# A vision tower with S4 and experts on one core: inputs laid out on the host, image groups staged into the attention loop

**Profiler page.** The page is one execution under the profiler, slowest core; times in us unless marked ns, Lnnn a source line. Parts: engine busy times, 40 slices in busy tenths (PEclk is TensorE's granted clock), DMA queues, the critical chain, the costliest instruction groups (busy, mean ns, idle before and its releaser), DMA issues.

```text
span 329.4 us, 4808 instructions
## 1 busy us (share of the span) xinstructions
PE 216.6 (66%) x1692; PEld 134.7 (41%) x1692; DVE 218.4 (66%) x587; ACT 115.6 (35%) x234; POOL 145.6 (44%) x145
## 2 busy tenths in 40 slices
PE   0443999575488959998699999986065202898500
PEld 0330566331224434694464444465064202576400
DVE  0351479995979996956988765798995800079920
ACT  1220273035256745512359556550332200232000
POOL 7700007219214464722513591183372577027772
PEclk9999999755589997977879999997555555799955
DMA  8999400000000000001000074960400011600000
GB/s 184 232 240 266 153 2 1 2 0 1 0 2 0 4 0 2 2 2 38 14 1 2 0 93 42 172 124 2 63 4 1 25 53 35 171 3 10 17 20 10
DMA packets 21376, 16.43 MB, mean 50 GB/s; under 512 B 17458, under 2 KB 19531, under 8 KB 20584
## 3 DMA queue, kind: packets, MB, share of 16 engines
q1 hardware_dynamic: 17732, 13.68, 20.3%
q0 software_dynamic: 1920, 1.54, 1.8%
q10 hardware_dynamic: 1702, 0.92, 1.4%
HBM read 11.71 MB, written 4.77 MB: 50 GB/s over the span
## 4 chain that ended last, share of the span: by engine, by line
PE 31%; DVE 29%; issue 13%; DMA 10%; POOL 10%; ACT 4%; POOLq 1%; ACTq 0%; DVEq 0%; SPq 0%
DMA wp<-in_L_tok_Wp 9%; PE ps L1258 4%; DVE bst L734 3%; POOL expert_slots L500 3%; POOL out L514 3%; PE ps L1400 3%; PE ps L1388 2%; PE ps L1365 2%; PE ps L1226 2%; DVE rv L1045 2%; DVE lsqd L744 2%; PE ps L1270 2%; PE ps L1411 2%; POOL lrs L410 2%; PE ps L1422 2%
## 5 line engine op out<-in xcount | busy, mean ns | idle before, releaser
L403 POOL TENSOR_TENSOR uu<-hh,lmean 65x512 f32<-65x512 f32 x14 | 14.8, 1055 | 80.3 <-DVE lmean L737 73.4
L417 POOL TENSOR_TENSOR rx<-rxt,rc 128x512 f32<-128x512 f32 x16 | 17.4, 1088 | 44.8 <-DVE rc L915 43.2
L514 POOL DMA_INDIRECT out<-rv x24 | 23.1, 961 | 21.1 <-DVE rv L1191 15.0
L410 POOL TENSOR_TENSOR lrs<-lvs,expo 65x8 f32<-65x8 f32 (+1 forms) x15 | 27.6, 1841 | 6.9 <-DVE lvs L746 6.9
L1215 PE MATMUL ps<-c_sb,rv 128*128 128x128 f32 x96 | 16.4, 337 | 13.8 <-DVE rv L772 10.1
L289 ACT COPY rxt<-ps 128x512 f32<-128x512 f32 x15 | 15.1, 1124 | 25.7 <-PE ps L1215 25.7
L500 POOL DMA_INDIRECT expert_slots<-rx,ixs x16 | 15.9, 995 | 13.8 <-DVE ixs L1169 9.3
L1215 PEld LDWEIGHTS ps<-c_sb,rv 128*128 128x128 f32 x96 | 14.3, 176 | 17.2 <-issue 16.6
L1226 PE MATMUL ps<-rxt,wp 128*64 128x512 f32 x48 | 14.8, 756 | 9.4 <-DMA wp<-in_L_tok_Wp 9.4
L1528 PE MATMUL ps<-c_sb 128*128 128x256 f32 x36 | 10.1, 444 | 15.9 <-DMA expert_slots<-rx,ixs 15.9
L1198 DVE TENSOR_SCALAR rz<-ps 128x336 f32<-128x336 f32 x8 | 4.0, 501 | 24.3 <-PE ps L1599 24.3
(11 more groups left out here) (243 smaller groups left out, 560.4 us busy)
## 6 DMA issues: line engine op xcount, KB each, us to landing
rx<-in_x SPq DMA_DIRECT2D x6, 1024.0 KB, 19.8
expert_slots<-rv SPq DMA_DIRECT2D x4, 341.2 KB, 20.3
kernel_windows<-kx SPq DMA_DIRECT2D x1, 1024.0 KB, 12.4
rxt<-kernel_windows SPq DMA_DIRECT2D x1, 1024.0 KB
rv<-expert_slots SPq DMA_DIRECT2D x3, 341.2 KB, 5.4
rx<-in_L_ffn_w SPq DMA_DIRECT2D x1, 512.0 KB
rxt<-in_L_ffn_w SPq DMA_DIRECT2D x1, 512.0 KB
out<-hh SPq DMA_DIRECT2D x1, 512.0 KB, 5.2
```

The source lines that it names most:

```text
L410: po.tensor_tensor(lrs[:, v, 0], lvs[:, v, 0], expo[0:L, 0:GB * n], ALU.pow).then_inc(ln_pow, 1)
L417: po.tensor_tensor(pp[p % 2].rearrange("p (h j) -> p h j", h=NH), sx[p % 3].rearrange("p (h j) -> p h j", h=NH), rc[:, p % 3].unsqueeze(2) ...
L514: po.indirect_dma_start(out=tokens_out, out_offset=bass.IndirectOffsetOnAxis(ap=row, axis=0), in_=xb[0:SP, k, D:2 * D], in_offset=None, bo ...
```

**Timings so far.**

- median of 3 runs: 335.15 us (333.09 to 336.99)
- the profiled execution, its own time: 331.6 us
- its span in the profile: 329.4 us
- busy, share of the span: PE, VectorE (DVE), ScalarE (ACT), GpSimd (POOL): 66%, 66%, 35%, 44%
- mean granted TensorE clock: 0.808
- granted clock from 70 to 90 us, from 100 to 120 us: 0.50, 1.00
- the chain that ended last, largest shares: PE 31%, DVE 29%, issue 13%, DMA 10%

**Task.**

```python
patches = x.reshape(b, C, NP, P, NP, P)
patches = patches.transpose(0, 2, 4, 1, 3, 5).reshape(b, NP * NP, C * P * P)
embedded = jnp.einsum('bnk,kd->bnd', patches, Wp) + bp
pos = jax.nn.relu(xy @ W1 + b1) @ W2 + b2
h = embedded + pos                      # b = 32, 64 tokens; a class token is put in front
...
# attention, 8 heads of 64, on _layernorm(h); the class token is row 0
scores = jnp.einsum('bihe,bjhe->bhij', q, k) / jnp.sqrt(e)      # masked: j < i only
out = jnp.einsum('bhij,bjhe->bihe', softmax(scores), v).reshape(b, t, h * e) @ Wu + bu
...
# S4, 64 features x 64 states, l = 65
g = (2.0 / step)[:, None] * ((1.0 - omega) / (1.0 + omega))[None, :]
r = 1.0 / (g[:, :, None] - lam[None, None, :])
k00 = jnp.einsum('hn,hln->hl', a0 * b0, r)                      # and k01, k10, k11
```

**Patch.** The host lays the inputs out: images as patches in four groups of eight images with the contraction on the partitions, weights in rows as the chip holds them, and the small S4, batch-norm and token parameters in two packed tables. The kernel has no patch re-ordering, transposes or copies left. `embed` takes one group of eight images; groups 0 and 1 go before the pair loop, groups 2 and 3 inside it, at pairs 1 and 4, with their token add, norm and transposes. The S4 coefficients are computed on VectorE while the images load, the table's outer product and shift move from GpSimd and VectorE to 32 small ScalarE activations, and three of the eight reciprocals go before the loop. GpSimd's zeroing of expert weights is gone, since those come packed with zeros, and the slots of the routed experts are blanked with eight transfers of three rows a partition instead of four of six. TensorE multiplies constants (`keep_warm`) between the first steps.

```diff
+        xg = [r.rearrange("p (k n) -> p k n", k=KT) for r in (rx[:, 0:3072], rx[:, 3072:6144], rx[:, 6144:9216], rxt[:, 0:3072])]
...
-                src = t["x"][16 * (c // CH):16 * (c // CH) + 16, c % CH].rearrange("b (g y) x -> b g (y x)", g=NG)
-                if c >= NX:
-                    sp.wait_ge(xr_ok, 2 * (c - NX + 1))
-                q = 2048 * (c % NX)
-                sp.dma_start(rx[:, q:q + 2048], src).then_inc(x_in[c], 16)
+            sp.dma_start(s4[:, :], t["s4"]).then_inc(s4_in, 16)
+            sp.dma_start(tok[:, :], t["tok"]).then_inc(tok_in, 16)
+            for g in range(G):
+                sp.dma_start(xg[g], t["x"][g]).then_inc(x_in[g], 16)
             sp.dma_start(cl[:, :], t["cl"]).then_inc(cl_in, 16)
...
-            sp.dma_start(wra[0:D, :], t["L0_ffn_Wr"]).then_inc(ffn_in, 16)
-            sp.dma_start(wra[D:L, :], t["L0_ffn_br"].unsqueeze(0)).then_inc(ffn_in, 16)
-            sp.dma_start(bof[:, :], t["L0_ffn_bo"]).then_inc(ffn_in, 16)
+            sp.dma_start(wra[:, :], t["wr"]).then_inc(ffn_in, 16)
+            sp.dma_start(bof[:, :], t["bo"]).then_inc(ffn_in, 16)
             sp.wait_ge(kk_done, 1)
-            sp.dma_start(w1r[0:D, :, :], t["L0_ffn_W1"].rearrange("e d h -> d e h")).then_inc(ffn_in, 16)
-            sp.dma_start(wof[:, :, :], t["L0_ffn_Wo"].rearrange("(p e) h d -> (e h) p d", e=2)).then_inc(ffn_in, 16)
+            sp.dma_start(rs[:, 3072:4352], t["ffn"]).then_inc(ffn_in, 16)
             sp.dma_start(csel[:, :], t["csel"]).then_inc(ffn_in, 16)
-            sp.wait_ge(w2_zero, 1)
-            for q in range(2):
-                sp.dma_start(w2f[D * q:D * q + D, :, D * q:D * q + D],
-                             t["L0_ffn_W2"].rearrange("(p e) h k -> e h p k", e=2)[q]).then_inc(ffn_in, 16)
...
-            for g in range(G):
+            for g in range(2):
                 centre(g)
                 root(g, 1)
-                if g == 1:
-
-                    po.wait_ge(g_exp, 1)
-                    po.wait_ge(cst_in, 16)
-                    po.tensor_tensor(g_w, gg[:, :].unsqueeze(2).broadcast_to([128, 32, L]),
-                                     ttab.unsqueeze(1).broadcast_to([128, 32, L]), ALU.mult).then_inc(g_outer, 1)
-            for g in range(G):
-                bias_u(g)
             for p in range(PAIRS + 4):
-                if p == 13:
-
-                    po.wait_ge(kk_done, 1)
-                    po.memset(w2f[:, :, :], 0.0).then_inc(w2_zero, 1)
-                    po.wait_ge(w2_zero, 1)
-                    po.memset(w1r[D:128, :, :], 0.0).then_inc(w2_zero, 1)
-                    po.wait_ge(w2_zero, 2)
+                if p in LATE:
+                    centre(2 + LATE.index(p))
+                    root(2 + LATE.index(p), 1)
                 if p < PAIRS:
                     norm(p)
+                if p in BIAS:
+                    bias_u(BIAS.index(p))
...
             sc.dma_start(c128[:, :], t["c128"]).then_inc(cst_in, 16)
-            sc.dma_start(wp[:, :, :], t["L0_tok_Wp"].rearrange("(k p) d -> p k d", p=128)).then_inc(wp_in, 16)
-            for w, n in zip(wqkv, "qkv"):
-                sc.dma_start(w[0:D, :], t[f"L0_attn_W{n}"]).then_inc(qkv_in, 16)
-                sc.dma_start(w[D:L, :], t[f"L0_attn_b{n}"].unsqueeze(0)).then_inc(qkv_in, 16)
-            sc.dma_start(wu[:, :, :], t["L0_attn_Wu"].rearrange("(h e) d -> e h d", e=128)).then_inc(qkv_in, 16)
-
...
-            def embedded(a):
-                sc.wait_ge(emb_done, a + 1)
-                sc.copy(et[:, a, :], bank(4)).then_inc(et_cp, 1)
+            sc.dma_start(rz[0:L, 0:1536], t["qkv"]).then_inc(qkv_in, 16)
+            sc.dma_start(wp[:, :, :], t["wp"]).then_inc(wp_in, 16)
+            sc.dma_start(wu[:, :, :], t["wu"]).then_inc(qkv_in, 16)
+
+            def embedded(g):
+                sc.wait_ge(emb_done, g + 1)
+                if g >= 2:
+                    sc.wait_ge(lt_done, g - 1)
+                sc.copy(et[:, g % 2, :], bank(EMB[g], 256)).then_inc(et_cp, 1)
...
-            patches(0)
-            patches(1)
-            patches(2)
+            sc.wait_ge(s4_in, 16)
+            sc.activation(gg[:, :], lsb, ACT.Exp, scale=-1.0).then_inc(g_exp, 1)
             sc.wait_ge(r_done, 1)
             sc.activation(rr[0:D, :], bank(6, NPOS, D), ACT.Relu).then_inc(r_cp, 1)
+            sc.wait_ge(g_exp, 1)
+            sc.wait_ge(g_lam, 3)
+            sc.wait_ge(cst_in, 16)
+            for h in range(32):
+                m = sc.activation(g_w[:, h, :], ttab, ACT.Identity, bias=wl[:, 1:2], scale=gg[:, h:h + 1])
+            m.then_inc(g_lin, 1)
             embedded(0)
-            patches(3)
-            patches(4)
-            sc.wait_ge(s4_in, 16 * N_S4)
-            sc.activation(gg[:, :], lsb[:, :], ACT.Exp, scale=-1.0).then_inc(g_exp, 1)
-            patches(5)
+            sc.wait_ge(g_lin, 1)
+            sc.activation(g_inv, g_w, ACT.Square).then_inc(g_sq, 1)
             embedded(1)
             for n in range(7):
                 prepared(0, n)
-                if n == 4:
-                    sc.wait_ge(g_shift, 1)
-                    sc.activation(g_inv, g_w, ACT.Square).then_inc(g_sq, 1)
             for p in range(PAIRS + 2):
-                g, r = p // 4 + 1, p % 4
-                if g < G:
-                    prepared(g, 2 * r)
+                for g, n in EARLY.get(p, ()):
+                    prepared(g, n)
+                if p in LATE:
+                    embedded(2 + LATE.index(p))
                 if p >= 2:
...
                     ve.wait_ge(pos_cp, 1)
                     ve.wait_ge(cls_in, 32)
-                ve.tensor_tensor(grp(hh[0:NPOS], g), bank(5 - g % 2, 512, NPOS).rearrange("p (b d) -> p b d", b=GB),
-                                 posb[:, :].unsqueeze(1).broadcast_to([NPOS, GB, D]), ALU.add).then_inc(h0_ok, 1)
-                ve.wait_ge(h0_ok, g + 1)
+                for a in range(2):
+                    ve.tensor_tensor(pairs_of(hh[0:NPOS], a, g, GB).rearrange("p (q j) d -> p q j d", q=2),
+                                     ps[D * a:D * a + D, TURN[g], 0:256].rearrange("p (j q d) -> p q j d", j=2, q=2),
+                                     posb[:, :].unsqueeze(1).unsqueeze(1).broadcast_to([NPOS, 2, 2, D]),
+                                     ALU.add).then_inc(h0_ok, 1)
...
+            def recips(n):
+
+                for q in range(recip_done[0], recip_done[0] + n):
+                    if q == 0:
+                        ve.wait_ge(g_den, 1)
+                    v = slice(4 * q, 4 * q + 4)
+                    ve.reciprocal(g_inv[:, v], g_inv[:, v]).then_inc(g_recip, 1)
+                recip_done[0] += n
...
-            chain(ve.tensor_scalar(ws[:, 0:2], lam[:, :], RSC, None, ALU.mult))
-            chain(ve.tensor_tensor(ws[:, 2:3], ws[:, 0:1], ws[:, 0:1], ALU.mult))
-            chain(ve.tensor_scalar(ws[:, 3:4], ws[:, 0:1], -RSC, None, ALU.mult))
-            ve.wait_ge(g_outer, 1)
-            ve.tensor_scalar(g_w, g_w, ws[:, 1:2], None, ALU.add).then_inc(g_shift, 1)
-            tokens(2)
-            tokens(3)
-            for g in range(2, 4):
-                mean(g)
-                var(g)
...
+            ve.tensor_scalar(g_inv, g_inv, wl[:, 2:3], None, ALU.add).then_inc(g_den, 1)
+            recips(2)
+            tokens(1)
+            mean(1)
+            var(1)
+            recips(1)
             scale(1)
...
-                if p < 8:
-
-                    v = slice(4 * p, 4 * p + 4)
-                    ve.reciprocal(g_inv[:, v], g_inv[:, v]).then_inc(g_recip, 1)
+                if p in LATE:
+                    tokens(2 + LATE.index(p))
+                    mean(2 + LATE.index(p))
+                    var(2 + LATE.index(p))
+                if p - 1 in LATE:
+                    scale(2 + LATE.index(p - 1))
+                if p in RECIP:
+                    recips(1)
                 if p >= 6 and (p - 6) % 4 == 0:
...
+            def embed(g):
+
+                pe.wait_ge(x_in[g], 16)
+                if g == 1:
+                    pe.wait_ge(et_cp, 1)
+                if g == 3:
+                    pe.wait_ge(v_cp, 8)
+                for k in range(KT):
+                    for q in range(2):
+                        m = pe.matmul(ps[D * q:D * q + D, EMB[g], 0:256], wp[:, k, :], xg[g][:, k, 256 * q:256 * q + 256],
+                                      start=(k == 0), stop=(k == KT - 1))
+                m.then_inc(emb_done, 1)
+
+            def turn_tokens(g):
+                pe.wait_ge(et_cp, g + 1)
+                if g == 1:
...
+                for j in range(2):
+                    m = pe.transpose(bank(TURN[g], 128, 128, 128 * j), et[:, g % 2, 128 * j:128 * j + 128], ident)
                 m.then_inc(lt_done, 1)
...
-            pe.matmul(bank(6, NPOS, D), w1t[:, :], cxy[:, :], start=True, stop=True).then_inc(r_done, 1)
+            keep_warm(4, 4)
+            pe.wait_ge(tok_in, 16)
+            pe.wait_ge(set_p, 1)
```

(152 more changed lines are left out.)

265 lines of the change are left out of this document (80 added, 185 removed).

**Predicted.** The prediction took the kernel as bound first by loading, then by a serial preparation. Its sum: 335 - 44 (earlier pair start) + 5 (longer pair loop) - 2 (behind the loop) = about 294; it predicted 293 us, range 280 to 309.

**Effect.** Run time went down by 5.8%.

| | before | changed |
|---|---|---|
| median of 4 runs | 334.12 us | 318.6 us (314.95 to 322.35) |
| ratio to before | | 0.9424 (0.9308 to 0.954) |
| profiled execution, its time and span | 331.6, 329.4 us | 315.51, 313.7 us |
| mean granted TensorE clock | 0.808 | 0.752 |

The changed kernel is faster, by 15.5 us between the medians and by 19 us by the ratio, where 42 were forecast. Its four executions took 314.95, 315.51, 321.68 and 322.35 us; the ratio uses the first two, since the others ran in a slower state, 2% longer. The profiled execution of the kernel before was quicker than the four of its median, so the spans differ by 15.7 us only.

A forecast was written before the change was run, and what follows sets the result against it.

The forecast's parts named there:

- the first wait: At the kernel's start: the chain rests on the embedding weights until 30.2 us, 28.99 us of it DMA.
- the tail: Behind the pair loop: about 175 us before, little changed; packed expert loads and dropped GpSimd memsets may give 2 us.
- The layer norm of the first group: Ahead of the pair loop: mean to scale of the first group takes 6 us.
- pairs starting near 44 us: Start of the pair loop: pairs start near 44 us instead of 88, taking 44 us off the path.
- the landing of the weights and images: At the kernel's start: first image group and embedding weights landed at about 16 us.
- VectorE's table work until 24: Ahead of the loop: embedding, with VectorE's table work around it, lasts from about 16 until 24 us.
- the transposes, keys and values: Last step ahead of the pair loop, after the scale: 13 us.
- the loop giving back 5 us: In the pair loop: late groups add about 5 us of VectorE each, three reciprocals leave; net 5 us added, 72 from 67.
- stalls of queues in order: In the pair loop: some stalls of in-order queues, named beside the two groups' work without a size of their own.
- way to slower: Weights trail images to 30 us, half-speed clock, late groups stall queues: start 65, loop 97, total 340 us; slower chance 0.02.
- the 72: Pair loop after the change, with two groups' embedding inside it: 72 us instead of 67.
- The loop before: Pair loop of the kernel before: attention from about 88 to 155 us, 67 us, last pair's row maximum at 154.68.

**Why the prediction had the direction right and the size wrong.**

**The main cause of the gain.** The pair loop of attention starts at 54.0 instead of 88.3 us, 34.3 us earlier, because less stands ahead of it: no slow weights, no patches to re-order, and less of the S4 table in between. The span fell by only 15.7 us because the loop itself grew by 20.3 us, from 70.6 to 90.9. That the inputs' layout and the shorter list ahead of the loop bring the gain, and not the staging of groups, is seen in two runs: with nothing but the embedding weights in long rows, the kernel before had its first pair 9.1 us earlier and took 0.9687 of its time, 10.5 us less; and with the two late groups embedded ahead of the loop again, the changed kernel still started its loop at 61.4 us, 26.9 before the old one, with all four groups embedded and normed in front of it as in the old one.

Of the 34.3 us, 13.7 lie ahead of the first token add (43.88 to 30.15 us) and 20.6 behind it. One piece of the second part is easy to miss. In the kernel before, VectorE's scale of group 0 took 5.48 us, where that of each other group took 0.68, and it ended just after GpSimd's outer product for the S4 table:

```profile
54.79 5.48 DVE L763 TENSOR_TENSOR uu<-uu,lrs 65x504 f32<-65x504 f32 x1
85.72 0.68 DVE L763 TENSOR_TENSOR uu<-uu,lrs 65x504 f32<-65x504 f32 x1
```

```profile
56.02 3.71 POOL L435 TENSOR_TENSOR rs<-gg,c_sb 128x2080 f32<-128x2080 f32 x1
```

The chain of waits runs through it. The change moved this product to ScalarE, and there the scale of group 0 takes 0.68 us. That the product stretched the scale is read from the trace, not tested. How the rest of the 34.3 us divides between the packed images, the dropped transposes and copies, and the S4 table was not separated either.

**Where the prediction was right.** It read the first wait rightly as the weights' load, and the tail as nearly untouched: 168.8 instead of 170.5 us behind the last row maximum, where 2 us were forecast. That match is luck, since the kernel before with repacked embedding weights alone, and its old code behind the loop, took 168.7 us there too. The layer norm of the first group was set at 6 us and took 6.5, from the token add at 30.15 to the end of the scale at 36.6.

**First wrong step: pairs starting near 44 us, measured 54.0.** The prediction took the landing of the weights and images (16 us) for the start of the embedding, with VectorE's table work until 24. It overlooked what stands ahead of the embedding in TensorE's own list: products of the attention weights that wait for one more load on the same semaphore (until 15.45 us), run at a granted clock of 0.50 (5.38 us), and six constant matmul calls behind them (4.70 us). The embedding began at 25.6 us. With a semaphore of its own for that load and without the constants it began at 12.87 us, with its inputs there earlier than the 16 us forecast, and the loop at 44.2: the missing 10 us were this wait and these constants. That this is the forecast 44 is partly chance, since ScalarE's small S4 activations (10.73 us, part of the change) held the embedding's copy until 19.7 us, the token add came at 20.6 instead of 24, and the transposes, keys and values took 17 instead of 13 us at a granted clock of 0.50. How much of the 10 us reaches the end is less sure. The early start alone took the kernel to 0.9323 of the time before, and its profiled execution lost 7.9 us behind the loop, where the routed experts ran at a granted clock of 0.50; with the late groups ahead of the loop as well, the span of the profiled execution went from 302.3 to 294.2 us.

**Second wrong step: the loop giving back 5 us, measured 20.3.** The prediction counted the work that enters the loop by VectorE's durations, 5 us a group, and took off the reciprocals that leave it. It named stalls of queues in order and gave them no size; only its way to slower had them, with a loop of 97 us, and the measured 90.9 is nearer to that. VectorE waited 3.60 and 2.83 us for TensorE to embed and turn the two groups, with its own row maxima of the next pair behind that wait, and then did 4 us of work at once; the steps from pair 1 to 2 and from pair 4 to 5 grew by 7.2 and 5.0 us. With constant products ahead of the loop the first of them ran at a granted clock of 1.00 for the most part, and the two were still 10.4 and 8.5 us long, so the waits and not the clock are most of it. With these groups ahead of the loop, between the steps that prepare group 0, the loop took 72.3 us, which by chance is the 72 that the prediction gave for a loop that has them inside. That move cost 7.4 us ahead of the loop, where VectorE and TensorE had idle time, and saved 18.6 in it: the kernel went to 0.9094 of the time before, 11 us better than the change. Staging the groups as they land was a loss of 11 us. With both steps undone, the early start and the groups ahead of the loop, the kernel took 299.1 us in the median of four (290.4 to 302.2), where 293 were forecast: these two terms are most of the miss.

**A smaller misreading.** The loop before was taken as 67 us, up to a row maximum at 154.68 us that was read as the last of 16; it is the fifteenth. The last is at 158.9 and the loop 70.6 us long. The row of these instructions that the prediction shows counts 15 of them, in a window that ends at 157 us.

**The clock.** The strongest way to slower put a clock at half speed into the loop. Ahead of the loop the granted clock was indeed 0.50 from 40 to 60 us (1.2 instead of 2.4 GHz). With TensorE kept busy by constants it was 1.00 from 40 to 50, and the kernel took 0.926 instead of 0.9424 of the time before, with intervals that overlap. But only 1.7 us of that came ahead of the loop, since the constants stand between the steps. Further on the S4 products, at 1.00 for most of their first part in the kernel before, fell to 0.50 early on in the changed one and took 3.4 us more between pairs 12 and 13. Why the clock fell there is open.

**The S4 work during the loads.** VectorE's coefficients were put back behind the loads, and the kernel took 0.9429 of the time before, first pair at 54.0 as in the change. In the change VectorE idles 6.4 us at that place, which is as long as the work.

**Loads.** The images come faster too. The transfers between 10 and 20 us, in the kernel before and in the changed one:

```profile
10.00:20.00 10.00, 6.49 (x30) 6.15 (x31) 4.00 (x6) 3.03 (x3) 4.77 (x10) 1.00 1.04 236
```

```profile
10.00:20.00 10.00, 4.86 (x23) 4.51 (x22) 5.33 (x22) 9.83 (x30) 0.00 (x0) 0.73 1.01 422
```

The last two columns are the share of the DMA engines that was busy, full in both, and GB/s: 236 and 422. The weights in rows of 256 B landed 29.0 us after their issue, later than any of the 1 MB images beside them (8.4 to 25.4 us); in rows of 1.5 KB, with the images as before, 9.8 us. The Trainium skill, in "DMA: Bandwidth & Descriptors", section "Queues, rings and completion order", says that each DMA engine goes round the queues it has work for packet by packet. By that rule a queue whose packets are small, beside one with large ones, gets few bytes a turn. The two landing times agree with that, and do not prove it.

**What to carry to other kernels.**

A transfer's landing is the start of a consumer only if nothing stands ahead of that consumer in its engine's list: look for semaphores that count two loads and for filler work there. Moving work into a loop "as it lands" is to be priced by what each engine, which runs its list in order, waits for there, and by the idle time that the work had in its old place, not by its busy time alone; here the staging brought the loop's start 7.4 us forward and made the loop 18.6 us longer. A gain early in a kernel is read at every later landmark, since the clock can give part of it back far behind the change.

**What was not expected of the hardware.**

The images moved at 422 instead of 236 GB/s with all DMA engines busy in both cases; with the embedding weights alone packed the rate was 221 GB/s, so it came with something else. The images' layout, 12 KB in a row for each partition in place of 8 KB, is the likeliest; the other loads were packed too, and neither was tested alone.

TensorE showed 15.00 of 15 us busy from 120 to 135 us at a granted clock of 0.52, and 32.00 of 32 us at 0.50 in the experts of the run with the early embedding, while the same experts ran at 0.97 in another run. So a busy engine did not by itself bring the clock back up in these stretches.
